# Two of three weight matrices of a gated MLP lose their pre-cast copy in DRAM and are cast while they are loaded

## What was changed

The bf16 copies of W1 and W3 in DRAM are dropped. The list of casts holds the 32 blocks of W2 alone, and two of them instead of six are issued behind each weight load of chunks 1 to 3. The up-projection loads its blocks from the float32 inputs, and the DMA casts them to bf16 on the way into the same buffers, in both passes.

```diff
-    W1Bd = nc.dram_tensor("W1Bd", [32, 128, NDT * 256], BF16)
-    W3Bd = nc.dram_tensor("W3Bd", [32, 128, NDT * 256], BF16)
     W2Bd = nc.dram_tensor("W2Bd", [32, 128, 4 * 1024], BF16)
...
-    cast_list = [(wd, ws, j)
-                 for ws, wd in ((W1T, W1Bd), (W3T, W3Bd), (W2T, W2Bd))
-                 for j in range(32)]
+    cast_list = [(W2Bd, W2T, j) for j in range(32)]
     cast_ptr = [0]
 
-    def emit_casts(g, kmax=6):
+    def emit_casts(g, kmax=2):
...
                     tk.wait(g, "pl", wcons[s1_], tk.tok("dwe"))
                     tk.inc(g.dma_start(
                         bass.AP(b1, 0, [[8192, 128], [1, 4096]]),
-                        bass.AP(W1Bd, gb * 128 * 4096, [[4096, 128], [1, 4096]]),
+                        bass.AP(W1T, gb * 128 * 4096, [[4096, 128], [1, 4096]]),
                     ), s1_, 16)
                     upt[("w1", gb)] = tk.tok(s1_)
                     tk.wait(g, "pl", wcons[s3_])
                     tk.inc(g.dma_start(
                         bass.AP(b3, 0, [[4096, 128], [1, 4096]]),
-                        bass.AP(W3Bd, gb * 128 * 4096, [[4096, 128], [1, 4096]]),
+                        bass.AP(W3T, gb * 128 * 4096, [[4096, 128], [1, 4096]]),
                     ), s3_, 16)
```

## The computation

```python
xn = _layernorm(x, axis=-1)
s = _L0_attn_ref(xn, Wq, bq, Wk, bk, Wv, bv, Wo, bo, rand_matrix)   # random-feature attention

# _L0_ffn_ref
up_gate = jnp.einsum('bsd,hd->bsh', x, W1)
up_lin = jnp.einsum('bsd,hd->bsh', x, W3)
hidden = jax.nn.silu(up_gate) * up_lin
hidden = fwht(hidden)                    # Walsh-Hadamard transform along 8192
out = jnp.einsum('bsh,dh->bsd', hidden, W2)

g = _silu(_L0_ffn_ref(xn, W1, W2, W3))
x = x + s * g
```

## Baseline

| what | value |
|---|---|
| time, median of 3 runs | 3641.1 us (3640.26 to 3643.37) |
| the profiled execution, its own time | 3634.54 us |
| span of its slowest core (core 3) | 3633.0 us |
| spans of the 8 cores | 3617.9 to 3633.0 us |
| TensorE matmul busy | 2080.7 us (57%) |
| VectorE busy | 1105.4 us (30%) |
| ScalarE busy | 758.9 us (21%) |
| GpSimd busy | 567.5 us (16%) |
| DMA queue issued by GpSimd | 361.90 MB, 50.1% of 16 engines' span |
| HBM read, written | 589.55 MB, 142.61 MB |

### Profiler output for the unedited kernel

How to read it: one execution, slowest core, us unless ns; L and a number is a source line. 1 busy time by engine, 2 the same in 40 slices (tenths; PEclk the granted TensorE clock), 3 DMA queues, 4 the chain that set the end, 5 groups by cost and what they waited for, 6 DMA issues and landing times.

```text
span 3633.0 us, 27952 instructions; the slowest of 8 cores (3617.9 to 3633.0 us)
## 1 busy us (share of the span) xinstructions
PE 2080.7 (57%) x9600; PEld 948.9 (26%) x9600; DVE 1105.4 (30%) x3388; ACT 758.9 (21%) x852; POOL 567.5 (16%) x635
## 2 busy tenths in 40 slices
PE   1924323332234224029399999339847999943887
PEld 0411101110021002015244444014313444410333
DVE  1236571343714456960212112310021112114000
ACT  4252104310053104012422222000033222210000
POOL 0202370023500333440000000000000000000000
PEclk9967656665556657559699999569978999975999
DMA  6599999999999991102234444764533444466453
GB/s 129 93 132 136 120 119 128 144 119 118 125 123 126 120 130 29 23 0 47 93 151 159 178 162 151 136 199 151 174 116 127 175 151 182 165 150 166 158 174 127
DMA packets 134091, 472.74 MB, mean 130 GB/s; under 512 B 11584, under 2 KB 93504, under 8 KB 97600
## 3 DMA queue, kind: packets, MB, share of 16 engines
q0 software_dynamic: 41152, 361.90, 50.1%
q1 hardware_dynamic: 50432, 75.50, 7.3%
q10 hardware_dynamic: 42368, 33.56, 3.8%
HBM read 589.55 MB, written 142.61 MB: 202 GB/s over the span
## 4 chain that ended last, share of the span: by engine, by line
PE 52%; DMA 13%; another core or an unknown queue 9%; DVE 9%; ACT 7%; POOL 6%; issue 3%; ACTq 1%; DVEq 0%; POOLq 0%; SPq 0%
PE p L993 12%; PE p L998 12%; PE p L1205 12%; PE p L375 7%; DMA U<-S 4%; PE p L839 3%; DMA XBa<-XBAT 3%; DVE U L1092 2%; POOL PSCR L771 2%; DVE TMP L751 2%; PE p L433 2%; DMA S<-U 1%; POOL PSCR L773 1%; DMA WA<-WKT 1%
## 5 line engine op out<-in xcount | busy, mean ns | idle before, releaser
L751 DVE SCALAR_TENSOR_TENSOR TMP<-QP,KP 128x128 bf16<-128x128 bf16 x1024 | 228.4, 288 | 298.3 <-POOL SBf L781 271.1
L1019 DVE TENSOR_TENSOR U<-GT,p 128x512 bf16<-128x512 bf16 x128 | 88.0, 687 | 757.6 <-ACT GT L1011 757.6
L1205 PE MATMUL p<-WA,U 128*128 128x512 bf16 x1024 | 234.3, 388 | 143.4 <-DMA U<-S 122.7
L1011 ACT ACT_TABLE_LOAD x128 | 164.2, 1283 | 685.5 <-PE p L998 674.9
L993 PE MATMUL p<-XNT,WA 128*128 128x512 bf16 x1024 | 234.9, 383 | 17.6 <-DMA W3A<-W3Bd 17.6
L645 PE MATMUL pT<-IDENTs,SBf 128*128 128x128 bf16 x128 | 15.0, 290 | 382.6 <-POOL SBf L781 238.4
L998 PE MATMUL p<-XNT,W3A 128*128 128x512 bf16 x1024 | 231.5, 379 | 0.0
L998 PE MATMUL p<-XNT,W3B 128*128 128x512 bf16 x1024 | 231.5, 379 | 0.0
L993 PE MATMUL p<-XNT,WB 128*128 128x512 bf16 x1024 | 231.4, 379 | 0.0
L1205 PE MATMUL p<-WB,U 128*128 128x512 bf16 x1024 | 227.9, 381 | 2.0 <-DMA WB<-W2Bd 2.0
L1237 DVE TENSOR_TENSOR TMPR<-SBf,GT 128x512 bf16<-128x512 bf16 x32 | 13.6, 425 | 590.7 <-ACT GT L1220 587.4
(11 more groups left out here) (160 smaller groups left out, 2634.1 us busy)
## 6 DMA issues: line engine op xcount, KB each, us to landing
W1Bd<-W1T POOLq DMA_DIRECT2D x32, 1024.0 KB, 120.5
W3Bd<-W3T POOLq DMA_DIRECT2D x32, 1024.0 KB, 150.6
W2Bd<-W2T POOLq DMA_DIRECT2D x32, 1024.0 KB, 144.8
WA<-W1Bd POOLq DMA_DIRECT2D x32, 1024.0 KB, 5.3
W3A<-W3Bd POOLq DMA_DIRECT2D x32, 1024.0 KB, 7.9
WB<-W1Bd POOLq DMA_DIRECT2D x32, 1024.0 KB, 5.1
W3B<-W3Bd POOLq DMA_DIRECT2D x32, 1024.0 KB, 7.1
WA<-W2Bd POOLq DMA_DIRECT2D x32, 1024.0 KB, 5.2
```

Of the source, the lines that this page charges most:

```text
L751: ins = v.scalar_tensor_tensor(ATMP[:, j * 128:(j + 1) * 128], qsl, 1.0 / 64.0, ksl, op0=ALU.mult, op1=ALU.mult, accum_out=ROWS[:, 96 + h ...
L1011: upt[("silu", a_)] = tk.inc(a.activation(GT[:, (a_ % 2) * 512:(a_ % 2) * 512 + t_chunk], pu[:, :t_chunk], AF.Silu), "ac")
L1019: upt[("gate", a_)] = tk.inc(v.tensor_tensor(U[:, a_ * t_chunk:(a_ + 1) * t_chunk], GT[:, (a_ % 2) * 512:(a_ % 2) * 512 + t_chunk], pl_[:, ...
L1205: last = t.matmul(bank[:, :], U[:, a_ * t_chunk + ts * 128: a_ * t_chunk + (ts + 1) * 128], buf[:, al * 1024 + dc * 512: al * 1024 + (dc + ...
```

## Expected

The prediction took attention chunks 1 to 3 as bound by the DMA engines and the up-projection as TensorE stalling slightly on float32 loads: 3641 - 400 + 65 = 3306 us, range 3210 to 3420 us.

## Timing with the edit

The edit saved 5.7% of the run time.

The kernel after the change takes 3427.0 us (median of 10 runs), the kernel before 3640.9 us (median of 10). The ratio is 0.943, with a 95% interval of 0.940 to 0.946: about 210 us saved. The profiled execution took 3430.15 us, its slowest core (core 4) has a span of 3428.6 us. HBM writes fall from 142.61 to 75.50 MB, HBM reads stay at 589.55 MB.

What follows compares the result with a forecast made beforehand.

Steps and rivals of the forecast that it cites:

- The attention's term: Attention chunks 1 to 3, bound by DMA: 270 us a chunk instead of 403 us, about 400 us saved.
- waits that come up behind: Attention chunks: some waits on top of the 239 us left without transfers, giving 270 us a chunk.
- The loss in the up-projection: Up-projection: float32 loads stall TensorE, 50 us over 64 blocks plus some 15 us where the passes begin, 65 us.
- The waiting of 0.8 us a block: Up-projection: TensorE stalls around 0.8 us a block on average while loads land, 64 x 0.8 = 50 us.
- The forecast's landing time: Up-projection: a block's load lands after 14.8 to 15.2 us, like a first-chunk weight load, against 14.5 us of TensorE work.
- The pass starts: Up-projection: some 15 us lost where the two passes begin.
- The rival, a limit of rate: Up-projection: float32 loads fall to 64 GB/s, 33 us a block, 1180 us more, near 4420 us; slower given 0.03.
- a milder form: Up-projection: float32 loads at 127 GB/s, 16.5 us a block, 130 us in all, ending near 3380 us; no separate chance.

## Afterwards

### Why the prediction had the sign right and the size wrong

The forecast was 3306 us, 335 us saved, in a range of 3210 to 3420 us. The kernel took 3427 us, 0.943 of the time before, some 210 us saved.

**The main cause of the faster time is the attention, which the casts had bound.** Before, the DMA's share was 1.00, 1.00 and 0.90 in the attention's chunks 1 to 3 (512 tokens each). With 64 of 96 cast blocks gone a chunk takes 300 us instead of 403 us and the stage ends 306 us sooner. With this part alone (the up-projection reading bf16 as before) the kernel took 0.9175 of the time before, 299 us less; with all 96 casts put back and the float32 loads kept the output projection, which follows the attention, started at 1601 us again, instead of 1303 us. This step of the forecast was right in kind.

**The attention's term was too large: 400 us forecast, 306 us measured.** This is the step that failed. The forecast took the transfers off the chain of work that ended last, took what was left, 239 us a chunk, as fixed, and added 31 us of waits that come up behind: 270 us. The waits were about right, 27 us a chunk for the input blocks (9% of the chain). The rest was not fixed: it measured 273 us, 34 us more a chunk. The work that the transfers had hidden came onto the chain. GpSimd's mixes (three of their four lines) held 5.8 + 3.5 + 2.1 = 11% of it before, 46 us a chunk, and 11.0 + 7.1 + 4.5 = 23% after, 68 us; TensorE's projections and these mixes now take turns, with VectorE's products in between. With three quarters of the mixes left out a chunk fell from 300 to 259 us; with nearly all casts left out it fell only to 291 us. So at 300 us it is the engines that bind, and no longer the DMA. With GpSimd's mixes moved ahead of its next weight load a chunk took 290 us and VectorE's products led the chain, at 20%: behind the turns of TensorE and GpSimd a path through VectorE lay only 10 us lower.

VectorE also gets slower beside GpSimd: its multiplication of 1024 elements has a median of 1225 ns in a chunk before and 1625 ns after, from 1217 to 3445 ns. How much of a chunk this costs is not shown: with the mixes moved ahead VectorE's busy time rose further, from 198 to 217 us, and the chunk got shorter. The multiplication in chunk 2 of the kernel before (engine, operation, count, ns min/median/max):

```profile
L621 DVE TENSOR_TENSOR TMP<-VB,ROWS x16: 1218/1225/2915, 728.0 to 930.7; 128x1024 bf16<-128x1024 bf16 x16
```

and of the kernel after:

```profile
L617 DVE TENSOR_TENSOR TMP<-VB,ROWS x16: 1217/1625/3445, 609.2 to 754.1; 128x1024 bf16<-128x1024 bf16 x16
```

The Trainium skill, SBUF — State Buffer, section Terms, says that VectorE and GpSimd share one pair of ports, and that the one that does not hold it is blocked for the other's whole instruction. These durations, up to 2.8 times the shortest, agree with it; no run separated the port from other causes.

**The loss in the up-projection was too small in the forecast: 65 us against about 100 us.** With the casts dropped but bf16 blocks read the kernel was 93 us faster than with float32; with the float32 loads alone, all casts kept, it was 101 us slower than before; the stages of core 4 give 115 us. The mechanism was the one foreseen: a block's loads have one block time, 14.2 us, and the second of them lands 15 to 16 us after issue. The waiting of 0.8 us a block was mis-sized: the passes grew by 44.7 and 43.3 us, 1.4 us a block. In the first pass 33 us of this are waits, 1.1 us a block, and 11 us are matmuls that ran slower (467.5 us of busy time against 456.4 for the same number of them), most of them right behind the longer waits, where the granted clock fell (0.72 on average over 6 us, then 1.00 again). The forecast had no term for these. Left out of the waits themselves is the 1 MB write of transformed tiles that goes out every fourth block: the waits at that spacing are the long ones, 2.5 to 4.4 us, and in the first pass they make 23 of 33 us of waiting behind the first block. The loads issued just before a write landed after 16.6 to 18.1 us, the others into the same buffer after 13.3 to 15.0 us. That the writes cause the waits is read from these times; no run took the writes away. The forecast's landing time, 14.8 to 15.2 us, came from loads that had no casts beside them; the first two of the same size in that stretch, issued together, had landed after 23.4 and 38.2 us. The pass starts, 15 us in the forecast, were 27 us.

**The rival, a limit of rate, did not hold.** The forecast's way to the other side was that with all cores reading float32 the loads fall to 64 GB/s, or in a milder form to 127 GB/s. The up-projection showed 147 GB/s, and 161 GB/s once a third set of buffers let the loads start a block earlier; that kernel's passes took 454 us, as with bf16, and 75 us of the loss came back. The loss is one of depth. That 3380 us, the sum of the milder form, lies nearer to the measured time than the forecast is luck: its limit was not there. The Trainium skill, DMA: Bandwidth & Descriptors, section Specifications, gives about 358 GB/s as what HBM yields a core. Here a pass with three sets reads 64 float32 blocks of 2 MB, 134 MB in 454 us, 296 GB/s, and no load but the first is late, which agrees with it.

**The range was too narrow** because both terms erred in the same direction: about 94 us too much gain and 30 to 50 us too little loss.

### What to carry to other kernels

Taking transfers off a saturated stage was worth less here than the transfers' share of the chain (306 us, where the chain showed 494 us): what they hid comes up. So the chain that is left when a term is taken off is at best a lower bound, and the work of the other engines has to be laid out again in their order of issue. A load that gets wider needs to be compared with the time that its buffers leave it, in its worst case (beside the periodic write), and not with the mean rate; a third set of buffers gave back 75 of about 95 us here. A wait can also cost more than its own length: the waits of 33 us in a pass came with 11 us of slower matmuls.

### What the runs showed of the hardware that was not expected

- A load that casts float32 to bf16 costs the DMA engines about twice the time of a bf16 load of the same size written: shares of 0.88 and 0.42 at 161 and 159 GB/s.
- With three sets of buffers core 4 read float32 weights at 296 GB/s (134 MB in 454 us) through a pass of the up-projection while the other seven cores did the same work, and on all eight cores no block but the first of a pass was waited for.
- Behind a wait of 4.4 us TensorE's granted clock averaged 0.72 over 6 us, and 15 matmuls took 5.3 us instead of 3.4 us.
- Moving GpSimd's mixes ahead in its queue shortened a chunk by 10 us and raised VectorE's busy time in it from 198 to 217 us.
